# An attention block on one core: the output's turn moved to ScalarE and GpSimd, one signal per slot, a new order of slots and of the first transfers

## The edit

Four things are altered in the attention stage. The turn of the output is no longer a slot: TensorE turns its first half ahead of unit 6 and its second half at the step's end, ScalarE copies each half from PSUM to the tile `oq`, VectorE takes one reciprocal of all sums in the next step after slot 2, and GpSimd multiplies there ahead of unit 2 (the result lands one place later in `v_all`, which has one place more). TensorE signals once for both banks of a slot or pair, where it signalled once for each bank. The slots are spread over the units by TensorE's columns, those of the product with v and a least size of 430 included. SyncE's first transfers stand in another order: quad 1 first, then the last stores of q and k, the first maxima, the constant rows, the maxima's other half, quad 2; `w_out` is loaded in the last step but one, and TensorE waits for the constant rows at the end of the first step.

```diff
-        at = [sum(cols[:u]) + cols[u] * (j + 1) / 2 for j in range(2)]
-        for a in at:
-            upto = round(NRED * a / sum(cols))
+        w = unit_cols(u)[1]
+        pair = w if unit_pairs(u) == 2 else 2 * max(w, LOAD_COLS)
+        cols += [pair, QH * unit_cols((u - LAG) % NU)[1] + (pair if unit_pairs(u) == 2 else 0)]
+    for k in range(2 * NU):
+        upto = round(NMAX * sum(cols[:k + 1]) / sum(cols))
 ...
+TURN_U = [6, NU]
+NORM_U = 2
+INV_R = 2
 ...
             def _(sp):
-                for k in range(2):
-                    turner.sync(sp, *turner.last_pair(k))
-                for s in range(1, BUFS):
-                    quad_in.load_rows(sp, qT[s], kT[s])
                 quad_in.load(sp, 1, 1, qT[1], kT[1])
-                for k in range(2, turner.UP):
+                for k in range(turner.UP):
                     turner.sync(sp, *turner.last_pair(k))
 ...
-                quad_in.load(sp, 2, 2, qT[2], kT[2])
-                turner.stored(sp, TILES)
-                sp.dma_start(wo_raw[:, :, :], w_out.rearrange("(t p) d -> p t d", p=P)).then_inc(wo_in, 16)
                 def step(n, s, i, left):
                     for c in sorted(range(2), key=lambda c: ROWS_U[c]):
                         if has_rows(left, c):
                             sp.wait_ge(exp_done, exp_number(n, left, ROWS_AT[c]) + 1)
                             send_rows((s + ROWS_Q[c]) % BUFS, c)
+                        if left == FIRST and c == 0:
+                            for k in range(1, BUFS):
+                                quad_in.load_rows(sp, qT[k], kT[k])
+                    if left == FIRST:
+                        quad_in.load(sp, 2, 2, qT[2], kT[2])
+                        turner.stored(sp, TILES)
+                    if left == 1:
+                        sp.dma_start(wo_raw[:, :, :], w_out.rearrange("(t p) d -> p t d", p=P)).then_inc(wo_in, 16)
 ...
             def _(pool):
+                def normalise(at, before):
+                    pool.wait_ge(inv_done, before + 1)
+                    pool.sem_inc(unit_seen, 1)
+                    dst = attn[:, bass.ds(at, 1), :, :].rearrange("p a b (h d) -> p (a b) h d", h=QH)
+                    o = oq[:, :, :].rearrange("p c (b h x) -> p (c b) h x", b=4, h=QH)
+                    pool.tensor_tensor(dst, o[:, :, :, 0:HD], inv[:, :, :].unsqueeze(3).broadcast_to([P, 2 * 4, QH, HD]),
+                                       ALU.mult).then_inc(normed, 1)
 ...
             def _(act):
+                def take_turned(n, left, c):
+                    act.wait_ge(turned, 2 * n + c + 3)
 ...
+                        act.wait_ge(normed, n + 1)
+                        act.activation(oq[:, c, :], ring[TURN_AT[c] % RING], ACT.Copy).then_inc(exp_done, 1)
 ...
+                                act.wait_ge(exp_out, unit_base(n, left) + pairs_before(left, u) + j + 1)
                                 for g in range(2):
-                                    act.wait_ge(exp_out[g], unit_base(n, left) + pairs_before(left, u) + j + 1)
 ...
             def _(v):
-                def normalise(n, slot, banks):
-                    for c in range(2):
-                        v.wait_ge(red_out[c], slot + 1)
-                        o = banks[c].rearrange("p (b h x) -> p b h x", b=4, h=QH)
-                        v.reciprocal(inv[:, 4 * c:4 * c + 4, :], o[:, :, :, HD]).then_inc(inv_done, 1)
-                        v.wait_ge(inv_done, 2 * n + c + 1)
-                        dst = attn[:, bass.ds(n, 1), 4 * c:4 * c + 4, :].rearrange("p a b (h d) -> p (a b) h d", h=QH)
-                        v.tensor_tensor(dst, o[:, :, :, 0:HD], inv[:, 4 * c:4 * c + 4, :].unsqueeze(3).broadcast_to([P, 4, QH, HD]),
-                                        ALU.mult).then_inc(red_done, 1)
+                def invert(upto):
+                    v.wait_ge(exp_done, upto)
+                    o = oq[:, :, :].rearrange("p c (b h x) -> p (c b) h x", b=4, h=QH)
+                    v.reciprocal(inv[:, :, :], o[:, :, :, HD]).then_inc(inv_done, 1)
 ...
             def _(pe):
-                            if x == n - 1 and (several or not diag):
-                                mm.then_inc(red_out[g], 1)
+                    if several or not diag:
+                        mm.then_inc(red_out, 1)
 ...
-                            if p == 1 or np == 2:
-                                mm.then_inc(exp_out[g], 1)
+                    mm.then_inc(exp_out, 1)
 ...
-                pe.wait_ge(quad_in.ones_in, quad_in.ROWS_IN * BUFS)
 ...
+                    if left == FIRST:
+                        pe.wait_ge(quad_in.ones_in, quad_in.ROWS_IN * BUFS)
```

More of the change, by code:

```diff
@@ L99 @@
 HEAD = 4
-TURN_R, NRED = 18, NMAX + 1
 FIRST, LAST = QUADS, 0
 def slot_at(r):
-    i = HEAD + r - (r > TURN_R)
-    return 1 + i // NMAX, i % NMAX
+    return 1 + (HEAD + r) // NMAX, (HEAD + r) % NMAX
 def slot_of_end(end):
-    return next(r for r in range(NRED) if r != TURN_R and slot_at(r)[1] == end)
+    return next(r for r in range(NMAX) if slot_at(r)[1] == end)
 def has_slot(left, r):
-    return r == TURN_R or slot_at(r)[0] <= left or left == LAST and r in WO_SLOTS
+    return slot_at(r)[0] <= left or left == LAST and r in WO_SLOTS
 def has_unit(left, u):
     return left < FIRST if u < NU1 else left >= 1
+LOAD_COLS = 430
 def spread():
-    out, done, cols = [], 0, [unit_cols(u)[1] for u in range(NU)]
+    out, done, cols = [], 0, []
     for u in range(NU):
-        at = [sum(cols[:u]) + cols[u] * (j + 1) / 2 for j in range(2)]
-        for a in at:
-            upto = round(NRED * a / sum(cols))
-            out.append(range(done, upto))
-            done = upto
+        w = unit_cols(u)[1]
[3 more added lines that the diff above has]
+        upto = round(NMAX * sum(cols[:k + 1]) / sum(cols))
+        out.append(range(done, upto))
+        done = upto
     return out
 SPREAD = spread()
-assert SPREAD[-1].stop == NRED
+assert SPREAD[-1].stop == NMAX
 def after_slot(r):
@@ L159, in places @@
 def places():
-    exp_at, rows_at, red_at, owner, n_exp = {}, {}, {}, {}, 0
+    exp_at, rows_at, turn_at, red_at, owner, n_exp = {}, {}, {}, {}, {}, 0
     at = 0
-    for u in range(NU):
+    for u in range(NU + 1):
+        if u in TURN_U:
+            turn_at[TURN_U.index(u)], owner[at] = at, ("exp", n_exp)
+            at, n_exp = at + 1, n_exp + 1
+        if u == NU:
+            break
         for c in range(2):
@@ L179, in places @@
                     at += 1
-    return exp_at, rows_at, red_at, owner, n_exp
-EXP_AT, ROWS_AT, RED_AT, OWNER, FULL_E = places()
+    return exp_at, rows_at, turn_at, red_at, owner, n_exp
+EXP_AT, ROWS_AT, TURN_AT, RED_AT, OWNER, FULL_E = places()
 PLACES = -(-len(OWNER) // RING) * RING
-FULL_X = FULL_E - 2
+FULL_X = FULL_E - 4
 def has_rows(left, c):
@@ L197, in has_place @@
         return has_slot(left, number // 2)
+    if at in TURN_AT.values():
+        return True
     if at in ROWS_AT.values():
@@ L221, in red_base @@
     if left == LAST:
-        return HEAD + (QUADS - 1) * NRED + count(1, "red") // 2
-    return (n + 1) * NRED + HEAD
+        return HEAD + (QUADS - 1) * NMAX + count(1, "red") // 2
+    return (n + 1) * NMAX + HEAD
 def unit_base(n, left):
@@ L234, in pairs_before @@
     return sum(unit_pairs(x) for x in range(u) if has_unit(left, x))
-assert count(BUFS, "exp") == FULL_E == count(2, "exp") and count(2, "red") == 2 * NRED
+assert count(BUFS, "exp") == FULL_E == count(2, "exp") and count(2, "red") == 2 * NMAX
 assert all(has_place(FIRST, at) for at in range(PLACES - 2 * RING, PLACES) if at in OWNER)
@@ L252, in build @@
         bank = [psum[:, i, :] for i in range(8)]
-        v_all = sb("v_all", [P, QUADS, SB, QH * HD], F32)
+        v_all = sb("v_all", [P, QUADS + 1, SB, QH * HD], F32)
         z_all = sb("z_all", [P, TILES, D], F32)
@@ L271, in build @@
         staged = sem("staged")
-        av = attn[:, :, :, :].rearrange("p (b m) k f -> p b m k f", b=B)
+        av = attn[:, 1:QUADS + 1, :, :].rearrange("p (b m) k f -> p b m k f", b=B)
         def stage(pool, n, i, t):
@@ L470, in project_stage @@
         PREP = len(prep_bank)
-        vt = v_all[:, :, :, :].rearrange("p (b m) k f -> p b m k f", b=B)
+        vt = v_all[:, 1:QUADS + 1, :, :].rearrange("p (b m) k f -> p b m k f", b=B)
         def groups(eng, body):
@@ L803, in attend_stage @@
         mrow = [sb(f"mrow{i}", [32, P], F32) for i in range(2)]
+        oq = turner.qk[1][:, 0, :, :]
         inv = sb("inv", [P, 2 * 4, QH], F32)
@@ L812, in attend_stage @@
         v_copied = sem("v_copied")
-        red_out = [sem(f"red_out{g}") for g in range(2)]
+        red_out = sem("red_out")
         red_done = sem("red_done")
@@ L818, in attend_stage @@
         rows_out = sem("rows_out")
-        exp_out = [sem(f"exp_out{g}") for g in range(2)]
+        exp_out = sem("exp_out")
         exp_done = sem("exp_done")
@@ L824, in attend_stage @@
         o_taken = sem("o_taken")
+        turned = sem("turned")
```

(75 more changed lines are left out.)

## The program it belongs to

```python
x = L0_attn_hidden_states                     # (2, 1024, 512)
xn = _layernorm(x)
qkv = clip(einsum('bsd,ed->bse', xn, w_qkv), -8, 8)
q, k = _layer_norm(q, ...), _layer_norm(k, ...)
scores = einsum('bqhd,bkhd->bhqk', q, k) * scale + slopes * (k_pos - q_pos)
probs = softmax(where(causal, scores, -inf))
attn = einsum('bhqk,bkhd->bqhd', probs, v)
s = einsum('bsd,ed->bse', attn, w_out)
g = silu(xn @ W.T + bias + lora_out)
return x + s * g
```

## The kernel as it stood

| what | value |
|---|---|
| time, median of 3 runs (lowest to highest) | 814.87 us (812.85 to 819.18) |
| profiled execution, its own time | 814.7 us |
| its span | 812.9 us |
| TensorE matmul / weight load busy | 744.3 us (92%) / 452.4 us (56%) |
| VectorE busy | 571.2 us (70%) |
| ScalarE busy | 435.0 us (54%) |
| GpSimd busy | 153.3 us (19%) |
| row maxima on VectorE, line 1176, x608 | 360.5 us, 655 ns each |
| exponents on ScalarE, line 969, x512 | 258.1 us, 578 ns each |

### Profiler output for the unedited kernel

How to read it: one execution, slowest core, us unless ns; L and a number is a source line. 1 busy time by engine, 2 the same in 40 slices (tenths; PEclk the granted TensorE clock), 3 DMA queues, 4 the chain that set the end, 5 groups by cost and what they waited for, 6 DMA issues and landing times. The chain is left out here.

```text
span 812.9 us, 16730 instructions
## 1 busy us (share of the span) xinstructions
PE 744.3 (92%) x5263; PEld 452.4 (56%) x5263; DVE 571.2 (70%) x1085; ACT 435.0 (54%) x906; POOL 153.3 (19%) x247
## 2 busy tenths in 40 slices
PE   3899999999965099999999999999999999998898
PEld 3688888888852054444444445444444444443686
DVE  1566666666546178988988888898898898871575
ACT  3214233243240066776776676676677677778332
POOL 4002121121140022122122112112212211211220
PEclk8799999999995589999999999999999999999999
DMA  9402332331937901673474275366357337000344
GB/s 288 178 26 91 104 124 91 109 116 65 181 117 107 196 2 30 73 95 53 52 98 61 38 98 72 46 79 87 46 64 98 49 51 100 2 2 1 104 155 155
DMA packets 44738, 71.24 MB, mean 88 GB/s; under 512 B 10372, under 2 KB 27988, under 8 KB 44652
## 3 DMA queue, kind: packets, MB, share of 16 engines
q1 hardware_dynamic: 44636, 67.60, 43.2%
q0 software_dynamic: 64, 3.15, 0.9%
HBM read 47.46 MB, written 24.12 MB: 88 GB/s over the span
## 5 line engine op out<-in xcount | busy, mean ns | idle before, releaser
L1176 DVE TENSOR_REDUCE top<-psum 128x1 f32<-128x512 f32 (+3 forms) x608 | 360.5, 655 | 73.5 <-PE psum L1024 55.4
L969 ACT ACTIVATE prob<-psum 128x512 f32<-128x512 f32 (+1 forms) x512 | 258.1, 578 | 136.2 <-PE psum L1059 135.5
L1038 PE MATMUL psum<-kT,qT 60*128 60x512 f32 (+3 forms) x768 | 176.9, 414 | 17.1 <-issue 10.7
L1059 PE MATMUL psum<-qT,kT 63*128 63x512 f32 (+3 forms) x768 | 162.6, 415 | 21.1 <-DMA qT<-mrow 18.3
L1076 PE MATMUL psum<-prob,vq 128*32 128x512 f32 (+3 forms) x1536 | 163.7, 498 | 3.7 <-POOL prob L919 1.3
L919 POOL TENSOR_SCALAR_AFFINE_SELECT prob<-prob 128x512 f32<-128x512 f32 x128 | 81.2, 635 | 414.5 <-ACT prob L969 237.8
L1059 PEld LDWEIGHTS psum<-qT,kT 63*128 63x128 f32 x768 | 77.3, 185 | 145.0 <-ACT prob L969 73.4
L1038 PEld LDWEIGHTS psum<-kT,qT 60*128 60x128 f32 x768 | 92.6, 193 | 69.6 <-DVE top L1176 31.2
L1024 PE MATMUL psum<-mask_k,mask_q 64*128 64x128 bf16 (+1 forms) x704 | 79.3, 273 | 1.2 <-PEq L488 1.2
L334 POOL TENSOR_TENSOR part<-full,part 128x512 fp32r<-128x512 f32 x32 | 41.3, 1290 | 192.0 <-ACT part L330 191.8
L647 PE MATMUL psum<-wt_hi,xT_hi 128*128 128x512 f32 x256 | 73.1, 407 | 1.2 <-DVE wt_lo L730 1.2
(11 more groups left out here) (92 smaller groups left out, 576.3 us busy)
## 6 DMA issues: line engine op xcount, KB each, us to landing
kT<-k_scratch SPq DMA_DIRECT2D x96, 128.0 KB
qT<-q_scratch SPq DMA_DIRECT2D x96, 128.0 KB
q_scratch<-part SPq DMA_DIRECT2D x32, 256.0 KB, 2.2
k_scratch<-part SPq DMA_DIRECT2D x32, 256.0 KB, 2.2
xt<-_attn_hidden_states_dram SPq DMA_DIRECT2D x16, 256.0 KB, 2.8
xc<-_attn_hidden_states_dram SPq DMA_DIRECT2D x16, 256.0 KB, 2.8
out_dram<-y SPq DMA_DIRECT2D x16, 256.0 KB, 2.0
kT<-alibi_scratch SPq DMA_DIRECT2D x32, 96.0 KB
```

The costliest lines, as they stand in the source:

```text
L969: act.activation(prob[u % NPROB][:, 2 * j + g, 0:w], src[:, 0:w], ACT.Exp).then_inc(exp_done, 1)
L1038: mm = pe.matmul(banks[g][:, x * w:(x + 1) * w], qT[s][rows, p, qb * P:(qb + 1) * P], kT[s][rows, p, kc * CW:kc * CW + w], start=not sever ...
L1059: mm = pe.matmul(ring[(at + g) % RING][:, k * w:(k + 1) * w], kT[s][rows, p, kb * P:(kb + 1) * P], qT[s][rows, p, q0:q0 + w], start=True, ...
L1176: v.tensor_reduce(dst, src, AX.X, ALU.max).then_inc(red_done, 1)
```

## Forecast, written ahead of the run

The prediction took VectorE as busiest in a step (23.8 of 28.0 us), with TensorE waiting for banks VectorE and ScalarE free. It summed 815 - 16 (beginning) - 22 (steps) + 2 (end) = 779 us, range 760 to 800.

## Timing with the edit

Change in run time: +8.9%.

The changed kernel took 890.0 us (median; 887.85 to 891.04) against 817.02 us on the same chip: a ratio of 1.0895, 95% interval 1.0836 to 1.0954. It is 73 us slower, where 36 us less were forecast.

The account below looks back on a forecast made before the run.

Parts of the forecast that it names:

- Spread and signals I count in that: Attention steps: new slot spread and single signals got no price of their own, counted within the 1.5 us a step.
- the sum: Whole kernel: 815 us less 16 at the beginning, less 22 in the steps, plus 2 at the end, 779 us.
- The steps: 15 attention steps, taken as 28.0 us each: 1.5 us less a step, 22 us in all.
- VectorE's relief: Normalisation in each step: VectorE keeps one reciprocal, freeing at most 2.4 us, of which 1.5 us a step was counted.
- The beginning: Start of attention: first maxima sent some ten microseconds earlier, gaining 16 of the 18 us TensorE stands idle.
- The end: End of attention: the chain over ScalarE, VectorE and GpSimd may cost 2 us more.
- The stated way to a slower kernel: Steps: ScalarE's copies in the ring cost 2 us more than VectorE gains, stores eat the beginning's gain; about 840 us; slower 0.05.

## Looking back

### Why the prediction was wrong

The main cause of the 73 us: the maxima of a quad's second half are turned to rows two units later in a step, ahead of unit 11 instead of unit 9. Their transfer then ends after TensorE has finished the step, so at nearly every step's start TensorE stands for 2.4 us and, after it goes on, runs some three microseconds at half its clock. The proof is the kernel before with that one place altered and nothing else: 881.68 us against 813.78, 8.3% slower, where the whole change made 9.0% (890.0 us against 817.02). The other way round, the changed kernel with the rows one unit earlier took 838.56 us, 51 us less.

Point by point:

- **"Spread and signals I count in that": this step failed.** The forecast took the new spread of the slots over the units for a matter of balance and gave it no price of its own. It didn't follow what else is worked out from the spread: the unit ahead of which the maxima are turned, two slots behind the slot that completes them. Dropping the output's turn from the slots is enough to move it: with the old formula over 19 slots the turn still stands ahead of unit 11, and that kernel took 864.97 us. The lists of waits of the kernel before couldn't warn of it, since a transfer that comes in time leaves no row there; its slack had to be worked out from the timeline. There ScalarE's copy ended at 522.5 us, and the step ended 5.8 us later; from the copy's end to landing the transfer takes 3.9. So there were 1.9 us of slack. In the changed kernel the copy ends only 1.4 us before the step does, 4.3 us later than before; less the slack, these are the 2.4 us of the wait.
- **The clock was not in the sum.** With 11 transposes put into the wait the granted clock stayed at 1.00 instead of 0.50, in each of the eleven steps without a branch, and the changed kernel took 864.53 us instead of 890.0, though a wait of 1.14 us was left. The rows came no sooner and the first exponents started no earlier behind the step's end (2.3 against 2.4 us), so these 25 us, about a third of the loss, are the lower clock. The Trainium skill, page "TensorE: Matmul & The Clock Gate", section "HAM oscillation — how this bites in real kernels", describes this pattern: a wait for a transfer in each tile lets the clock fall each time, and every tile starts cold. The trace agrees, with a wait of 2.4 us once in a step of 34: 1.00 before the wait shown, 0.92 in the first microsecond behind it and then 0.50, and a mean between 0.86 and 0.95 in each of the 14 steps, where it was 1.00.
- **The steps, forecast at 1.5 us less each, were 4.84 us more** (34.08 against 29.24). The forecast also took a step for 28.0 us, from the 20 reciprocals that happened to fall into a stretch of 280. The gain it claimed for VectorE's relief, with the signals counted in, is right in sign and three times too large: with the old spread and the rows ahead of unit 9 a step without a branch takes 28.7 us, 0.5 us less than before.
- **The beginning was right, a little too large.** 16 us were forecast, by sending the first maxima sooner; the first full step starts 12.7 us earlier. The maxima go out as soon as ScalarE has them, 8.5 us sooner than before, and TensorE's wait of 18.3 us for them is gone. TensorE's first slots start 5.1 us later than before, behind the stores queued after quad 1, as the forecast feared; that cause is read from the trace.
- **The end cost 21.2 us where 2 were forecast.** The forecast's chain over ScalarE, VectorE and GpSimd is its small part: from the last product with v to the first copy of the next stage it is 3.8 us, where it was 2.3. The rest is the late rows again (2.3 and 3.2 us at the starts of the last two steps), 1.5 us of waiting for `w_out`, which is now loaded in the last step but one, and a clock that was 0.65 in the last step where it was 1.00. With the old spread and the rows back ahead of unit 9 the end is still 8.7 us longer than before. How these share in it was read from the traces and not tested one by one.
- **The stated way to a slower kernel named the wrong part.** ScalarE's copies were to hold up the ring by more than VectorE gains. With the late rows and the spread undone and the copies kept, a step takes 28.7 us against 29.24 before: with the copies in, nothing is lost.

The order of the slots has a smaller share: the old spread takes 25 us off with the rows still late, and with the spread kept and the rows one unit earlier a step is 30.0 us, against 28.7 with both undone. In those 30.0 us TensorE also waits about half a microsecond a step for VectorE's maxima at the earlier turn (8.3 us in 16 waits), so not all of it is the order.

A further loss appeared with these repairs. With the old spread and the rows ahead of unit 9 the kernel took 821.15 us, no faster than before, though it starts 15.2 us earlier and its usual step is shorter: three steps behind the loop's branch take 36 us, about 22.7 us more in all than three usual ones, with TensorE idle for 5 to 6 us in each, then at a clock of 0.50, and with nine more blocks each in the instruction queue. Without them it would take about 798 us, an estimate from these steps that no run shows: some 18 us under the kernel before, half of the forecast gain. The changed kernel has two such waits itself, in steps of 35.5 and 35.7 us. The Trainium skill, page "Runtime: NRT & Kernel Launch", section "Instruction fetch mechanics", says that a taken branch whose target isn't held forces a fetch before the engine can go on. The trace agrees with that much. Why the kernel before isn't fetched again (22 blocks in all), nor the kernel before with late rows (22 blocks), and the changed ones are, no run here settles; with the loop shifted by some 128 instructions all three waits were there, and each long step was some 2 us shorter.

### What to carry to other kernels

When a schedule is worked out from a table, look up everything that reads the table before pricing a change to it: here a formula for balance also moved the place of a small transfer that the next step begins with. A transfer that comes in time leaves no row among the waits, so its slack has to be read from the timeline, from the moment it is issued to the first instruction that needs it. And a short stall of TensorE at every step is to be priced with the slower work behind it, not by its length alone.

### What the runs showed of the hardware

- At the seam shown, a wait of 2.4 us is followed within a microsecond by about three microseconds of work at a granted clock of 0.50; with a wait of 1.14 us behind 1.36 us of transposes the clock stayed at 1.00.
- Four transfers of 4 KB take 2.6 us to issue from one queue and land some 1.2 us after the last, 3.8 us from ScalarE's copy to TensorE's start, in each of the seams shown.
- A loop's branch back can cost TensorE 2.5 to 5.9 us of idle time, with nine blocks of 16 KB of instructions each, and the same code can differ from one turn to the next: in the changed kernel two of three branches fetched (18 blocks more than before), with the rows one unit earlier one of three (9 blocks more). The runs of that kernel spread from 827.3 to 850.6 us; that the fetches make this spread was not shown.
